# V projections moved ahead of the last Q transposes, POOL's residual sum moved into the attention, K and Q stored in operand-row order

**Profiler page.** One profiled execution on the slowest core, in us unless ns is written; L12 is line 12 of the kernel. 1 busy time (PEld: TensorE's weight loads), 2 busy tenths in 40 slices (PEclk: granted clock), 3 DMA queues, 4 the chain that ended last, 5 costly groups with the idle time before them and its releaser, 6 DMA issues.

```text
span 7691.5 us, 121535 instructions
## 1 busy us (share of the span) xinstructions
PE 6988.5 (91%) x46976; PEld 2463.3 (32%) x46976; DVE 6459.1 (84%) x11991; ACT 4729.7 (61%) x5823; POOL 411.4 (5%) x268
## 2 busy tenths in 40 slices
PE   5999888999699988899979998799997999879998
PEld 2222352222322245222332224522233222452222
DVE  6999658997799965899779995589977999558996
ACT  2777533777277753477727775347772777525776
POOL 2000010000200001000020000100002000010000
PEclk7999997999699999799969999879996999988999
DMA  4110011110311001111031100111103110011110
GB/s 103 16 19 1 1 34 33 18 18 12 77 18 18 1 1 38 30 18 18 12 77 18 18 1 1 42 25 18 18 13 77 18 18 1 1 49 18 18 18 23
DMA packets 142614, 184.10 MB, mean 24 GB/s; under 512 B 26176, under 2 KB 123328, under 8 KB 142016
## 3 DMA queue, kind: packets, MB, share of 16 engines
q1 hardware_dynamic: 142016, 176.10, 11.7%
HBM read 116.23 MB, written 58.72 MB: 23 GB/s over the span
## 4 chain that ended last, share of the span: by engine, by line
DVE 74%; PE 18%; issue 4%; ACT 3%; SPq 1%; DMA 0%; DVEq 0%; PEldq 0%; ACTq 0%
DVE pmax L793 62%; PE ps L1102 3%; PE ps L1051 3%; PE ps L1281 3%; PE ps L1133 3%; ACT work L513 2%; PE ps L1113 2%; DVE st_words L747 2%; PE ps L1144 1%; SPq L300 1%; PE ps L1220 1%; PE ps L1044 1%; DVE x_res L857 1%; PE ps L1201 1%; DVE st_words L750 1%
## 5 line engine op out<-in xcount | busy, mean ns | idle before, releaser
L793 DVE TENSOR_REDUCE pmax<-ps 128x1 f32<-128x512 f32 x8192 | 5096.5, 684 | 310.5 <-PE ps L1133 265.9
L513 ACT ACTIVATE work<-ps 128x1024 f32<-128x1024 f32 x4096 | 3995.9, 1021 | 1237.9 <-PE ps L1113 1225.8
L1113 PE MATMUL ps<-work,k 64*128 64x512 bf16 (+1 forms) x16384 | 3200.4, 380 | 5.9
L1133 PE MATMUL ps<-k,work 64*128 64x512 bf16 x8192 | 2899.3, 402 | 212.9 <-DVE pmax L793 107.5
L1144 PE MATMUL ps<-work 128*32 128x512 f32 x16384 | 2182.1, 605 | 4.8 <-ACT work L513 4.8
L1113 PEld LDWEIGHTS ps<-work,k 64*128 64x128 bf16 (+1 forms) x16384 | 964.3, 94 | 2093.6 <-ACT work L513 1581.0
L1133 PEld LDWEIGHTS ps<-k,work 64*128 64x128 bf16 x8192 | 746.7, 94 | 1564.0 <-DVE pmax L793 1150.6
L1144 PEld LDWEIGHTS ps<-work 128*32 128x32 f32 x16384 | 322.5, 108 | 510.8 <-issue 494.5
L811 DVE RECIPROCAL rden<-ps 128x16 f32<-128x16 f32 x128 | 32.4, 253 | 426.5 <-PE ps L1201 425.4
L503 ACT COPY work<-ps 128x512 f32<-128x512 f32 x64 | 37.5, 586 | 566.7 <-PE ps L1102 566.7
L1102 PE MATMUL ps<-wv,work 128*128 128x256 f32 x512 | 265.4, 674 | 0.0
(11 more groups left out here) (141 smaller groups left out, 3920.7 us busy)
## 6 DMA issues: line engine op xcount, KB each, us to landing
k<-k_scr SPq DMA_DIRECT2D x288, 128.0 KB, 6.0
work<-q_scr SPq DMA_DIRECT2D x288, 128.0 KB, 11.9
k_scr<-work SPq DMA_DIRECT2D x64, 384.0 KB, 2.6
q_scr<-work SPq DMA_DIRECT2D x64, 384.0 KB, 2.6
k<-k_scr SPq DMA_DIRECT2D x384, 32.0 KB, 1.8
work<-q_scr SPq DMA_DIRECT2D x384, 32.0 KB, 1.8
work<-in_x SPq DMA_DIRECT2D x20, 512.0 KB, 5.3
out<-x_res SPq DMA_DIRECT2D x16, 512.0 KB, 3.2
```

What stands on the lines that cost most here:

```text
L513: act.activation(prob[:, g % 2, 2 * half:2 * half + 2, :], ps[:, E_BANK + 2 * half:E_BANK + 2 * half + 2, :], ACT.Exp)\
L793: ve.tensor_reduce(pmax[:, at:at + 1], ps[:, bank, :], AX.X, ALU.max).then_inc(max_free, 1)
L1113: return pe.matmul(ps[:, E_BANK + 2 * (h % LOW) + h // LOW, :], k6[rows, at_k:at_k + P], q6[rows, at_q:at_q + CH], start=not rest, stop=bo ...
L1133: pe.matmul(ps[:, bank, :], q6[lead_rows(h), at_q:at_q + P], k6[lead_rows(h), at_k:at_k + CH], start=True, stop=True).then_inc(max_ready, 1)
```

**Starting point.**

- median of 3 runs: 7692.15 us (7690.74 to 7695.28)
- profiled execution: 7693.33 us, its span 7691.5 us
- busy: PE 91%, DVE 84%, ACT 61%, POOL 5%
- granted clock of TensorE: 0.924 in the mean; 0.50 from 2060 to 2100 us, 1.00 from 2120 to 2760 us
- DVE row maxima (L793): 8192, 684 ns each, 5096.5 us busy
- V projections (L1102): 512 matmuls, 265.4 us busy; weight loads 323 ns each
- POOL sums into x_res: L405: 16 of 2.58 us (median); L420: 4 of 8.80 us
- operand loads: K 6.0 us, Q 11.9 us from issue to landing for a whole group (128 KB); 1.8 us for a chunk (32 KB)

**Reference program.**

```python
def ffn(x):                                # x is layer-normed; 16 heads of 16
    q, k, v = heads(Wq, bq), heads(Wk, bk), heads(Wv, bv)
    q_norm = q / norm(q)
    q_scaled = (q_norm + query_embedding) * softplus(temperature)
    attn = softmax(q_scaled @ k.T / sqrt(16))
    h = attn @ v
    gates = softmax(h @ Wr.T + br); top3 = ...; sw = softmax(h @ Ws.T + bs)
    out = h * masked_gates.sum(-1)
    return out @ Wp.T + bp
x = x + 0.5 * ffn(layernorm(x))
x = x + recurrence(layernorm(x))
x = x + 0.5 * ffn(layernorm(x))
```

**Modification.** V's matmuls run as a block after the last K projection and before the last chunk's Q transposes, and ACT copies V before it reads that Q. POOL no longer adds `bp` to the residual beside the projections: it adds it once per layer after V's bias, in layer 0 to a copy of x that SP loads again from DRAM. K and Q lie in DRAM in the order of the operand's rows, with the repeated parts written twice; a chunk or a group of K, or of Q, is loaded by 4 DMAs in place of 12, two for each block of rows. Of Q only chunk 0 is loaded before the first tile; chunks 1 to 3 follow in one load.

```diff
-            def load_rows(op, scr, parts, hg, t0, t1, loaded):
-                for r in range(NPROD):
-                    for pair in range(2):
-                        row = 64 * pair + HD * (r % LEADING)
...
+            def load_rows(op, scr, count, hg, rest, t0, t1, loaded):
+                first = block_of(hg, rest)
+                for pair in range(2):
+                    head = (hg * HPG + pair * LOW) * HD
+                    sp.dma_start(op[64 * pair:64 * pair + count * HD, first:first + LOW * S]
+                                 .rearrange("r (h t) -> r h t", h=LOW)[:, :, t0:t1],
+                                 scr[head:head + LOW * HD, :, t0:t1].rearrange("(h d) r t -> (d r) h t", h=LOW))\
+                      .then_inc(loaded, 16)
...
-                        sp.dma_start(k_scr[:, kt * P:(kt + 1) * P, c * CH:(c + 1) * CH].rearrange("r p t -> p r t"),
-                                     kst[:, kt, :, :]).then_inc(k_stored[kt], 16)
-                    if c >= 1:
-                        load_q0(c - 1)
+                        for half in range(2):
+                            sp.dma_start(k_lead[rows, 2 * half:2 * half + 2, at], kst[:, kt, 0:2, :])\
+                              .then_inc(k_stored[kt], 16)
+                        sp.dma_start(k_rest[rows, :, at], kst[:, kt, 0:3:2, :]).then_inc(k_stored[kt], 16)
+                    if c == 1:
+                        load_q0(0, 1, q0_loaded)
                 load_k0(C - 1)
                 store_q(C - 1)
-                load_q0(C - 1)
+                load_q0(1, C, q0_rest)
                 load_operands(1)
+                if layer == 0:
+                    xb = io["x"][bass.ds(b, 1), :, :].rearrange("o (t p) d -> p (o t) d", p=P)
+                    for c in range(C):
+                        sp.wait_ge(x_out[c], (b + 1) * 16)
+                        sp.dma_start(x_res[:, c * TPC:(c + 1) * TPC, :], xb[:, c * TPC:(c + 1) * TPC, :])\
+                          .then_inc(x_again[c], 16)
...
                 for c in range(C):                               # POOL
-                    if layer == 0:
-                        gp.wait_ge(xn_ready, s * C + c + 1)
-                        gp.wait_ge(x_out[c], (b + 1) * 16)
-                        rows = slice(c * TPC, (c + 1) * TPC)
-                        gp.tensor_tensor(x_res[:, rows, :], x_next[:, rows, :],
-                                         bp[:, :].unsqueeze(1).broadcast_to([P, TPC, D]), ALU.add).then_inc(x_moved, 1)
...
-                if layer == 1:
-                    gp.wait_ge(xn_ready, (s + 1) * C)
-                    gp.tensor_tensor(x_res[:, :, :], x_res[:, :, :],
-                                     bp[:, :].unsqueeze(1).broadcast_to([P, KT, D]), ALU.add).then_inc(bp_added, 1)
...
                     gp.tensor_tensor(rows, rows, bias, ALU.add).then_inc(v_ready, 1)
+                if layer == 0:
+                    for c in range(C):
+                        gp.wait_ge(x_again[c], (b + 1) * 16)
+                gp.wait_ge(v_ready, (s + 1) * C)
+                waited(gp)
+                gp.tensor_tensor(x_res[:, :, :], x_res[:, :, :],
+                                 bp[:, :].unsqueeze(1).broadcast_to([P, KT, D]), ALU.add).then_inc(bp_added, 1)
...
                     if c + 1 < C:                                # PE
                         queries(c + 1)
+                    else:
+                        pe.wait_ge(q_added, n + 2)
+                        for t in range(KT):
+                            values(t)
                     pe.wait_ge(q_done, n + 2)
...
-                pe.wait_ge(q0_loaded, 32 * NPROD * (s + 1) * (C - 1))
+                pe.wait_ge(q0_loaded, HEADS_IN * (s + 1))
                 for e in range(RING_PRO):
                     if e == NT:
                         pe.wait_ge(q0_rest, ...)
                         pe.wait_ge(ops_loaded, GROUP_IN)
                     element(e)
-                    if e % 4 == 3 and e // 4 < KT:
-                        values(e // 4)
```

More of the change, by code:

```diff
@@ L44 @@
 MT_LAG = 8
[L45 to L48, removed]
+LEADING, REST = 4, 2
 SHIFT = 2
@@ L54 @@
 LN_SET, LN_EXP_SET = 5, 6
+Q_SLOT = (1, 2, 0)
+K_SLOT = (0, 1, 2)
 class Steps:
@@ L82, in build @@
     RING_PRO = NT + 4 * LEAD + 1
-    GROUP_IN = 16 * 2 * 2 * NPROD
+    HEADS_IN = 16 * 4
+    GROUP_IN = 2 * HEADS_IN
+    STORED = 16 * 3
     counts = {}
@@ L107, in rest_rows @@
     def rest_rows(h):
-        return slice(64 * (h // LOW), 64 * (h // LOW) + (NPROD - LEADING) * HD + SHIFT)
+        return slice(64 * (h // LOW), 64 * (h // LOW) + REST * HD + SHIFT)
     def block_of(hg, rest):
@@ L206, in build @@
         ps = ctx.enter_context(nc.psum_tensor("ps", [P, 8, CH], F32))
-        k_scr = nc.dram_tensor("k_scr", [3, D, S], BF16, kind="Internal").ap()
-        q_scr = nc.dram_tensor("q_scr", [3, D, S], BF16, kind="Internal").ap()
+        k_lead = nc.dram_tensor("k_lead", [D, LEADING, S], BF16, kind="Internal").ap()
+        q_lead = nc.dram_tensor("q_lead", [D, LEADING, S], BF16, kind="Internal").ap()
+        k_rest = nc.dram_tensor("k_rest", [D, REST, S], BF16, kind="Internal").ap()
+        q_rest = nc.dram_tensor("q_rest", [D, REST, S], BF16, kind="Internal").ap()
         consts_in = sem("consts_in")
@@ L218, in build @@
         x_out = [sem(f"x_out{c}") for c in range(C)]
+        x_again = [sem(f"x_again{c}") for c in range(C)]
         dve = Steps(sem("dve_step"), totals.get("dve", 0))
@@ L228, in build @@
         q_added, q_ss = sem("q_added"), sem("q_ss")
-        ms_ready, ms2_ready, x_moved = sem("ms_ready"), sem("ms2_ready"), sem("x_moved")
+        ms_ready, ms2_ready = sem("ms_ready"), sem("ms2_ready")
         q_sq, q_rn, q_done = sem("q_sq"), sem("q_rn"), sem("q_done")
@@ L291, in _, with load_k, load_q, ffn @@
                 sp.dma_start(dst, src).then_inc(consts_in, 16)
-            def load_rows(op, scr, parts, hg, t0, t1, loaded):
-                for r in range(NPROD):
-                    for pair in range(2):
-                        row = 64 * pair + HD * (r % LEADING)
[L298 to L303, removed]
+            def load_rows(op, scr, count, hg, rest, t0, t1, loaded):
[6 more added lines that the diff above has]
+                      .then_inc(loaded, 16)
+            def load_k(hg, t0, t1, loaded):
+                load_rows(k6, k_lead, LEADING, hg, 0, t0, t1, loaded)
+                load_rows(k6, k_rest, REST, hg, 1, t0, t1, loaded)
+            def load_q(hg, t0, t1, loaded):
+                load_rows(q6, q_lead, LEADING, hg, 0, t0, t1, loaded)
+                load_rows(q6, q_rest, REST, hg, 1, t0, t1, loaded)
             def load_operands(hg):
-                load_rows(k6, k_scr, K_PART, hg, 0, S, ops_loaded)
-                load_rows(q6, q_scr, Q_PART, hg, 0, S, ops_loaded)
-            def ffn(s):
+                load_k(hg, 0, S, ops_loaded)
+                load_q(hg, 0, S, ops_loaded)
+            def ffn(b, s, layer):
                 def store_q(c):
@@ L312, in store_q, with load_q0 @@
                         sp.wait_ge(q_parts, s * KIN * C + KIN * c + kt + 1)
-                        sp.dma_start(q_scr[:, kt * P:(kt + 1) * P, c * CH:(c + 1) * CH].rearrange("r p t -> p r t"),
-                                     qst[:, kt, :, :]).then_inc(q_stored[kt], 16)
+                        rows, at = slice(kt * P, (kt + 1) * P), slice(c * CH, (c + 1) * CH)
+                        for part in range(2):
+                            sp.dma_start(q_lead[rows, 2 * part:2 * part + 2, at],
+                                         qst[:, kt, Q_SLOT[part]:Q_SLOT[part] + 1, :].broadcast_to([P, 2, CH]))\
+                              .then_inc(q_stored[kt], 16)
+                        sp.dma_start(q_rest[rows, :, at], qst[:, kt, 0:2, :]).then_inc(q_stored[kt], 16)
                 def load_k0(c):
                     for stored in k_stored:
-                        sp.wait_ge(stored, (s * C + c + 1) * 16)
-                    load_rows(k6, k_scr, K_PART, 0, c * CH, (c + 1) * CH, k0_loaded)
-                def load_q0(c):
+                        sp.wait_ge(stored, (s * C + c + 1) * STORED)
+                    load_k(0, c * CH, (c + 1) * CH, k0_loaded)
+                def load_q0(c0, c1, loaded):
                     for stored in q_stored:
-                        sp.wait_ge(stored, (s * C + c + 1) * 16)
-                    load_rows(q6, q_scr, Q_PART, 0, c * CH, (c + 1) * CH, q0_loaded if c < C - 1 else q0_rest)
+                        sp.wait_ge(stored, (s * C + c1) * STORED)
+                    load_q(0, c0 * CH, c1 * CH, loaded)
                 for c in range(C):
@@ L370, in _ @@
                 for layer in range(2):
-                    ffn(b * 2 + layer)
+                    ffn(b, b * 2 + layer, layer)
                 sp.wait_ge(attn_done, (b + 1) * 2)
@@ L416, in ffn @@
                           .then_inc(k_parts, 1)
-                if layer == 1:
-                    gp.wait_ge(xn_ready, (s + 1) * C)
```

(46 more changed lines are left out.)

**Outcome.** Change in run time: -3.0%.

The changed kernel takes 7458.72 us (median of 4 runs, 7458.25 to 7460.31) beside 7691.44 us for the kernel before in the same comparison: a ratio of 0.9698 (95% interval 0.9681 to 0.9715), 233 us less. The profiled execution's span went from 7691.5 to 7457.1 us.

A forecast was written before the change was run, and what follows sets the result against it. It took waits over DVE, SP's load issue and PE as the bound: 23 us per layer from the ring plus tiles 4 to 8 us sooner, about 28, 225 over eight, giving 7468 us, 8 in 10 between 7425 and 7545.

The forecast's parts named there:

- PE shared the ring's first 64 tiles with V, and DVE would set the pace without it: 23 us a layer: First 64 score tiles of a layer: without V a round falls from 3.93 us to DVE's 2.48, sixteen rounds returning 23 us.
- V at its new place runs at 2.4 GHz, 13.8 us: Before the last transposes: V follows without a gap, 64 matmuls at 0.216 us, 13.8 us, about 6 beyond the old idle time.
- POOL's sums lock DVE out; taking them off that path gives back 4 us in a first and 8.5 us in a second layer: Before the tiles: DVE multiplies and additions slow beside POOL's sums; moving these returns 4 us, first layer, 8.5 us, second.
- less 5 us where the late sum meets the last Q cuts: Second layer: POOL's 8.8 us sum right after V can catch DVE's last Q cuts; 5 us given back.
- The last K load lands about 5 us earlier: Before the first tile: fewer issues than the twelve Q loads ahead land it about 5 us earlier, roughly hiding V's extra 6.
- DVE's last cuts then start the tiles: At the first score tile: with the K load earlier, DVE's last cuts are what the tiles wait for; no separate size given.
- The tiles start 4 to 8 us sooner: Start of each layer's score tiles: net of V's block, K load and POOL's sums, 4 to 8 us sooner.
- V's extra 6 us: Before the last transposes: V's 13.8 us on PE exceeds the old idle time of 7.71 us by about 6 us.
- the load's 5: Before the first tile: the last K load landing about 5 us earlier because fewer loads are issued.
- the sums' 4 or 3.5: Before the tiles: gain from moving POOL's sums, 4 us in first layers; in second layers 8.5 us less 5 given back.
- The way to a slower end (V at 1.2 GHz, tile 64 held by the larger late loads): V at 1.2 GHz, POOL's lock and late loads holding tile 64 leave nothing of 23 us: about 7715 us; slower 0.04.

**Why the prediction was right.**

The forecast was 7468 us, 225 us less; 7458.72 us were measured, 233 us less. The main cause of the gain is that V's projections left the ring, the 85 score tiles that run ahead of the exponentials: the eight rings together went from 622.2 to 422.4 us, 200 of the 234 us by which the profiled span fell. A first layer below is layer 0 of a batch, a second layer is layer 1. Point by point:

- **PE shared the ring's first 64 tiles with V, and DVE would set the pace without it: 23 us a layer.** Right: the ring shrank from 77.8 us to 51.9 us in second and 53.7 us in first layers, 25.0 us in the mean. A tile takes 0.60 us, a little under the 0.62 us reckoned from four maxima in 2.48 us. With V moved alone the kernel took 7537.7 us beside 7677.5 us, and its ring was 51.9 us in all eight layers; with everything but V's move it took 7630.3 us. That separates V's place from the rest.
- **V at its new place runs at 2.4 GHz, 13.8 us.** Right: 64 matmuls took 13.83 us at a granted clock of 1.00, straight behind the K projections, in which the clock rose from its 1.2 GHz level.
- **POOL's sums lock DVE out; taking them off that path gives back 4 us in a first and 8.5 us in a second layer, less 5 us where the late sum meets the last Q cuts.** Right in kind, too small in size: against the same kernel with the sums beside the projections, the late sums started the rings 6.5 us per layer earlier, not 4 and 3.5. The late sum locked a cast for 8.92 us, and holding it back started the ring 5.4 us earlier still in second layers, near the 5 us reckoned. The Trainium skill (SBUF — State Buffer, "Who interferes with whom") says that DVE and GpSimd share one pair of SBUF ports as an exclusive lock, and that `tensor_reduce` never takes part on this chip; the trace agrees: multiplies, subtractions and casts waited, and maxima read from PSUM did not slow down beside a sum of 8.81 us.
- **The last K load lands about 5 us earlier.** About right: from the end of the last chunk's K cut (into bf16 parts) to the first tile pass 8.4 us in a first layer, against 13.3 us with V moved alone and the old loads. Storage and loads alone were worth 4.2 us per layer.
- **DVE's last cuts then start the tiles.** So in second layers, where DVE's cast was locked. In first layers the last K load started them: PE waited 10.97 us for it, because the K cut itself had come late.
- **The tiles start 4 to 8 us sooner.** This is the term that was mis-sized, and its working does not give it: V's extra 6 us, the load's 5 and the sums' 4 or 3.5 add up to 3 us in a first and 2.5 us in a second layer. They started 3.9 us sooner in the mean. Taken one after the other, V's move with its bias made the start 6.8 us later, the new loads 4.2 us and the late sums 6.5 us earlier, so that the mean lies near the range is in part luck. I priced V's block by PE's time and left out what follows it on POOL: four bias additions of 2.2 to 2.6 us, which now fall on DVE's last multiplies of Q and on the last K cut. DVE rows of 0.4 to 0.7 us beside them take 1.8 to 2.7 us. With bias and sum both held back the stage ahead of the rings was 61 us shorter in all and the kernel took 7394.6 us; the bias is 36 us of that. Then the rings started only 1.7 us per layer later than with everything but V's move: the extra time on PE was hidden as forecast, the lock was the cost. The ring's extra 2 us per layer hid this in the total.
- **The way to a slower end (V at 1.2 GHz, tile 64 held by the larger late loads).** Neither happened: V ran at 2.4 GHz, and a ring of 51.9 us is 85 tiles at 0.60 us (51 us) with no wait in it.

The parts do not add up exactly. V's move is worth 140 us alone, the rest 47 us alone, together 233 us; in the profiled spans the difference is only 16 us. Without V's move the late sum fell on DVE's splitting of the first maxima and made seven of the eight rings 86.0 us long in place of 77.8 us.

**What to carry to other kernels.**

When two streams share an engine and a third engine idles for it, price the stage without one of them by the pace of the engine that idled, and look for a place where the shared engine waits anyway: here V's 14 us went into a wait of 8, and with POOL's bias out of the way that moved the ring's start by 1.7 us. When work moves on one engine, follow what it releases on the others: V's move brought POOL's bias under DVE's cuts, which no row of PE shows. A long POOL instruction with no hurry belongs beside DVE work that reads PSUM, started by a semaphore that says so, not by the first moment at which it can run; the few casts and subtractions between the maxima still wait for it (1.9 and 8.2 us here).

**What the runs showed of the hardware.**

- PE stayed at the 1.2 GHz level through the whole ring with V (56.3 us busy in 62.1 us, granted clock 0.50). In the kernel with all but V's move, one ring of the eight ran in part at the higher level (granted clock 0.78 in the mean of it) and took 66.8 us where the others took 86.0. The windows view of that kernel, for the first part of the fast ring and of a slow one (columns as above), and two of POOL's rows in the fast ring:

```profile
1161.59:1195.00 33.41, 28.75 (x97) 12.34 (x96) 29.85 (x49) 3.29 (x6) 4.35 (x2) 0.88 0.70 163
...
1992.52:2030.00 37.48, 33.88 (x76) 13.43 (x76) 24.44 (x40) 2.35 (x4) 4.33 (x2) 0.50 0.80 201
```

```profile
1174.90 2.17 POOL L439 TENSOR_TENSOR work<-work,bv 128x1024 f32<-128x1024 f32 x1 [26.07 <-ACT work L514]
1185.11 2.17 POOL L439 TENSOR_TENSOR work<-work,bv 128x1024 f32<-128x1024 f32 x1 [8.04 <-ACT work L514]
```

  The same kind of work ran at 0.88 and at 0.50. One bias addition follows four rounds of four tiles with their V: 10.2 us in the fast ring, 2.55 us a round, where a slow round takes 3.93 us and DVE's maxima alone about 2.4. So in this one ring V cost little, and most of what its move gained hangs on the 1.2 GHz level of the ring. The four times of this kernel scatter by 26 us (7612.4 to 7638.5), those of the kernel before by 23 and 39 us, each fastest where the mean granted clock was highest (0.933, 0.929 and 0.930); those of the changed kernel by 2 us, its ring set by DVE. What decides whether the clock rises there stays open, and that it rose in such rings of the unprofiled runs is not shown.
- The lock does not depend on the size of what waits: two subtractions of 8 elements a partition waited 8.4 us for POOL's 8.80 us sum.
